# Gating fused into the output-projection stage of a transformer layer, with wider buffers and fuller barriers

**Profiler page.** One profiled execution on the slowest core, in us unless ns is written; L12 is line 12 of the kernel. 1 busy time (PEld: TensorE's weight loads), 2 busy tenths in 40 slices (PEclk: granted clock), 3 DMA queues, 4 the chain that ended last, 5 costly groups with the idle time before them and its releaser, 6 DMA issues.

```text
span 6890.3 us, 55477 instructions; the slowest of 8 cores (6856.7 to 6890.3 us)
## 1 busy us (share of the span) xinstructions
PE 4893.1 (71%) x19860; PEld 1881.6 (27%) x19860; DVE 1625.3 (24%) x2619; ACT 1013.8 (15%) x1675; POOL 373.4 (5%) x381
## 2 busy tenths in 40 slices
PE   0232336637878877452499998999979999899998
PEld 0010112101111112121233343334433443344333
DVE  0011213112222222434222221222212222222222
ACT  0010112314444443000000000000000000000000
POOL 0202202000000000000000000000000000000000
PEclk9666668768888888776699999999989999899999
DMA  9985481994000001232433434343344333533333
GB/s 146 112 114 69 78 107 46 109 113 78 13 13 14 13 13 41 98 122 74 149 132 122 147 135 171 122 147 135 126 168 147 135 126 131 178 140 124 133 122 110
DMA packets 226778, 735.67 MB, mean 107 GB/s; under 512 B 9928, under 2 KB 63304, under 8 KB 223056
## 3 DMA queue, kind: packets, MB, share of 16 engines
q0 software_dynamic: 128288, 585.17, 34.9%
q1 hardware_dynamic: 98224, 146.96, 6.4%
HBM read 805.52 MB, written 172.00 MB: 142 GB/s over the span
## 4 chain that ended last, share of the span: by engine, by line
PE 63%; DVE 12%; DMA 10%; another core or an unknown queue 9%; issue 3%; POOL 2%; ACT 1%; DVEq 0%; SPq 0%; POOLq 0%; ACTq 0%
PE pb L843 15%; PE pb L870 14%; PE pb L923 12%; PE pb L508 5%; PE pb L535 5%; DVE acc L76 4%; PE pb L532 4%; DMA w2h<-s_w2c 3%; DVE rows L76 3%; PE pb L612 3%; PE pb L400 3%; DMA s_qt<-qst 3%; DMA xn2q<-s_xn 1%; POOL xn L76 1%
## 5 line engine op out<-in xcount | busy, mean ns | idle before, releaser
L923 PE MATMUL pb<-ubf,w2h 128*128 128x512 bf16 x4608 | 1078.3, 397 | 184.2 <-DMA w2h<-s_w2c 110.2
L843 PE MATMUL pb<-xe,w1b 128*128 128x512 bf16 x4096 | 970.8, 392 | 83.9 <-DVE acc L76 81.4
L870 PE MATMUL pb<-xe,w3b 128*128 128x512 bf16 x4096 | 889.3, 379 | 0.0
L76 ACT ACTIVATE et<-pb 128x512 bf16<-128x512 f32 x1024 | 612.4, 598 | 848.1 <-PE pb L508 819.1
L400 PE MATMUL pb<-xn,wqbf 128*128 128x512 bf16 x1024 | 264.4, 426 | 601.3 <-ACT qf L76 414.1
L923 PEld LDWEIGHTS pb<-ubf,w2h 128*128 128x128 bf16 x4608 | 467.5, 101 | 789.2 <-issue 295.0
L76 DVE TENSOR_TENSOR ubf<-ubf,pb 128x512 bf16<-128x512 bf16 x288 | 198.0, 688 | 1944.2 <-PE pb L870 1944.2
L76 ACT ACTIVATE ubf<-pb 128x512 bf16<-128x512 f32 x288 | 172.2, 598 | 3016.6 <-PE pb L843 2993.4
L843 PEld LDWEIGHTS pb<-xe,w1b 128*128 128x128 bf16 x4096 | 409.3, 100 | 640.2 <-issue 214.2
L76 DVE SCALAR_TENSOR_TENSOR acc<-pb,acc 128x512 f32<-128x512 f32 x576 | 398.6, 692 | 732.8 <-PE pb L923 680.6
L870 PEld LDWEIGHTS pb<-xe,w3b 128*128 128x128 bf16 x4096 | 400.7, 98 | 483.4
(11 more groups left out here) (90 smaller groups left out, 1930.7 us busy)
## 6 DMA issues: line engine op xcount, KB each, us to landing
w1b<-s_w POOLq DMA_DIRECT2D x36, 4096.0 KB, 15.4
w3b<-s_w POOLq DMA_DIRECT2D x36, 4096.0 KB, 15.5
w2h<-s_w2c POOLq DMA_DIRECT2D x144, 1024.0 KB, 6.7
s_w<-w1t POOLq DMA_DIRECT2D x9, 4096.0 KB, 151.2
s_w<-w3t POOLq DMA_DIRECT2D x9, 4096.0 KB, 148.9
s_w2c<-w2t POOLq DMA_DIRECT2D x9, 4096.0 KB, 215.8
xf<-xt SPq DMA_DIRECT2D x4, 4096.0 KB, 15.0
xfc<-xt SPq DMA_DIRECT2D x4, 4096.0 KB, 20.0
```

The lines of the kernel that those rows point to most:

```text
L76: instr = fn(*a, **k)
L843: mm = nc.tensor.matmul(pb[oc][:, 0:512], w1b[:, dc * HID + oc * 128: dc * HID + (oc + 1) * 128], rhs_buf[:, dc * 512:(dc + 1) * 512], sta ...
L870: mm = nc.tensor.matmul(pb[oc][:, 0:512], w3b[:, dc * HID + oc * 128: dc * HID + (oc + 1) * 128], rhs_buf[:, dc * 512:(dc + 1) * 512], sta ...
L923: mm = nc.tensor.matmul(pb[j][:, 0:512], w2h[buf][:, hc4 * 1024 + j * 128: hc4 * 1024 + (j + 1) * 128], hbf[:, hc * 512:(hc + 1) * 512], s ...
```

**Timings so far.**

| what | value |
|---|---|
| time before, median of 2 runs | 7123.76 us (6911.87 to 7335.64) |
| profiled execution, its own time | 6891.4 us |
| its span (slowest core; others from 6856.7) | 6890.3 us |
| TensorE matmul busy | 4893.1 us (71%) |
| VectorE / ScalarE / GpSimd busy | 1625.3 / 1013.8 / 373.4 us |
| q, k, v projection matmuls (L400), 1024 of one group | 426 ns each |
| mean granted TensorE clock, die 0 / die 1 | 0.847 / 0.849 |
| chain that ended last: PE / DVE / DMA | 63% / 12% / 10% |

**Reference program.**

```python
x = x + _L0_attn_ref(_layernorm(x, axis=-1), wq, bq, wk, bk, wv, bv, wo, bo)
x = x + _L0_ffn_ref(_layernorm(x, axis=-1), gate_w, w1, w2, w3, sw1, sw2, sw3)
...
scores = jax.nn.sigmoid((xt @ gate_w.T).astype(jnp.float32))
top_scores, sel = jax.lax.top_k(scores, K)       # K = 2
...
for e in range(E):                               # E = 8, D = 2048, HID = 1024
    h = jax.nn.silu(routed_x @ w1[e].T) * (routed_x @ w3[e].T)
    out_r = out_r + h @ w2[e].T * m
shared = jax.nn.silu(xt @ sw1.T) * (xt @ sw3.T) @ sw2.T
```

**Patch.** The separate gate stage and its barrier go. The `wo` loop runs five times: turn `tc` does the projection and residual of quarter `tc`, then layernorm, store and gate of quarter `tc - 1`, the gate reading `xn2b` in place. `xfc` has two buffers in place of one. The sigmoid is built from `Exp`, an addition and a reciprocal. In the first stage the statistics use four buffers in place of two, GpSimd subtracts in place, and the first projection group may take its first eight chunks when half of `xn` is there. Barriers also wait for GpSimd and for every DMA counter.

```diff
         def phase_barrier():
             for eng in (TE, SC, VE, SY, GP):
                 eng.wait(cP, cP.n)
                 eng.wait(cA, cA.n)
                 eng.wait(cV, cV.n)
+                eng.wait(cQ, cQ.n)
+                for dctr in all_dma_ctrs:
+                    eng.wait(dctr, dctr.n)
...
-                    spp = dc % 2
-                    if dc >= 2:
-                        VE.wait(cP, p_sq[dc - 2])
+                    spp = dc % 4
+                    if dc >= 4:
+                        VE.wait(cP, p_sq[dc - 4])
...
-                    NQ.tensor_sub(tmpq[tpp][:], xf[:, dc * CT:(dc + 1) * CT], bcm[:])
+                    NQ.tensor_sub(xf[:, dc * CT:(dc + 1) * CT],
+                                  xf[:, dc * CT:(dc + 1) * CT], bcm[:])
...
-                    TE.wait(cQ, q_xn)
+                    TE.wait(cQ, q_xn_half)
...
                     for dc in range(DC):
+                        if dc == DC // 2:
+                            TE.wait(cQ, q_xn)
...
-            for tc in range(4):
+            for tc in range(5):
                 b = tc % 2
...
+                if tc < 4:
+                    SY.wait(cP, aoc_free[b])
+                    lda = ... aoc[b] <- s_ao
+                    SY.wait(d_st[b], xfc_free[b])
+                    ldx = ... xfc[b] <- xt
+                    for oc in range(DC):
+                        ... 16 matmuls, bias, residual as before
+                    v_xmid[tc] = cV.n
+                    ... s_xmid <- xfc[b]
+                if tc >= 1:
+                    v_xn2 = emit_layernorm(xfc[pb_], xn2b, CT, xbt, sqt, tmp1, None)
+                    SY.wait(cV, v_xn2)
+                    st2 = ... s_xn2 <- xn2b
+                    for tt in range(4):
+                        TE.wait(cV, v_xn2)
...
+                        for dc in range(DC):
+                            mm = nc.tensor.matmul(
+                                pb[6][:, 0:8],
+                                xn2b[:, dc * CT + tt * 128:
+                                     dc * CT + (tt + 1) * 128],
+                                gwbf[:, dc * 8:(dc + 1) * 8], ...)
+                        NS.activation(sgt[:, tt * 8:(tt + 1) * 8],
+                                      pb[6][:, 0:8], AF.Exp, scale=-1.0)
+                    NV.tensor_scalar_add(maskt[:], sgt[:], 1.0)
+                    NV.reciprocal(sctm[:], maskt[:])
+                    ... ranking, mask, transpose as before
+                    cb_store = d_cf.inc(nc.sync.dma_start(s_cf[qq], cbsb[:]), 16)
+                    SY.wait(d_cf, cb_store)
+                    ... cft <- s_cf[qq]
-        phase_barrier()
-        with ExitStack() as ph3g:
-            ... gate stage: xn2q <- s_xn2, then the same gate per quarter
```

More of the change, by code:

```diff
@@ L198, in emit_cache @@
                     cache_state["i"] += 1
-        emit_cache(2)
+        all_dma_ctrs = ([d_cn, d_wa, d_wc, d_qs[0], d_qs[1], d_q3, d_cf,
+                         d_qe, d_acc, d_yt, d_w1, d_w3] + d_xf + d_rp +
+                        d_qh + d_ao + d_ac + d_xc + d_st + d_w2)
         def phase_barrier():
@@ L206, in phase_barrier @@
                 eng.wait(cV, cV.n)
-        ln_state = {"stat_free": 0, "bc_free": 0}
+                eng.wait(cQ, cQ.n)
+                for dctr in all_dma_ctrs:
+                    eng.wait(dctr, dctr.n)
+        ln_state = {"stat_free": [], "bc_free": []}
         def emit_layernorm(xsrc, dst_bf, ct, xbt, sqt, tmp1, ld_wait):
@@ L224, in emit_layernorm @@
                 if dc == 0:
-                    TE.wait(cV, ln_state["stat_free"])
+                    for wctr, wval in ln_state["stat_free"]:
+                        TE.wait(wctr, wval)
                 nc.tensor.matmul(pb[6][0:1, 0:ct], onesc[:], xbt[bbb][:, 0:ct],
@@ L242, in emit_layernorm @@
             NV.tensor_sub(v_sl, m2_sl, t_sl)
-            ln_state["stat_free"] = cV.n
+            ln_state["stat_free"] = [(cV, cV.n)]
             SC.wait(cV, cV.n)
@@ L251, in emit_layernorm @@
             TE.wait(cV, v_mrb)
-            TE.wait(cV, ln_state["bc_free"])
+            for wctr, wval in ln_state["bc_free"]:
+                TE.wait(wctr, wval)
             nc.tensor.matmul(pb[4][:, 0:ct], onesr[:], rowsb[0:1, 0:ct],
@@ L264, in emit_layernorm @@
                                             tmp1[bbb][:, 0:ct], pb[5][:, 0:ct])
-            ln_state["bc_free"] = cV.n
+            ln_state["bc_free"] = [(cV, cV.n)]
             return cV.n
@@ L279, in build_program @@
             rp = [e1(nc.sbuf_tensor("rp0", [128, 4 * CT], F32))]
-            xbt = [e1(nc.sbuf_tensor(f"xbt{i}", [128, CT], BF16)) for i in range(2)]
-            sqt = [e1(nc.sbuf_tensor(f"sqt{i}", [128, CT], BF16)) for i in range(2)]
+            xbt = [e1(nc.sbuf_tensor(f"xbt{i}", [128, CT], BF16)) for i in range(4)]
+            sqt = [e1(nc.sbuf_tensor(f"sqt{i}", [128, CT], BF16)) for i in range(4)]
             xn = [e1(nc.sbuf_tensor(f"xn{i}", [128, DC * CT], BF16)) for i in range(2)]
@@ L284, in build_program @@
             bcr = e1(nc.sbuf_tensor("bcr", [128, CT], F32))
-            tmpq = [e1(nc.sbuf_tensor(f"tmpq{i}", [128, CT], F32)) for i in range(2)]
             qst = [e1(nc.sbuf_tensor(f"qst{i}", [128, CT], BF16)) for i in range(2)]
@@ L357, in build_program @@
                 TE.wait(cV, v_mrb)
-                TE.wait(cA, ln_state["bc_free"])
+                for wctr, wval in ln_state["bc_free"]:
+                    TE.wait(wctr, wval)
                 nc.tensor.matmul(pb[4][:, 0:ct], onesr[:], rowsb[0:1, 0:ct],
@@ L368, in build_program @@
                 NS.copy(bcr[:], pb[5][:, 0:ct])
-                ln_state["bc_free"] = cA.n
+                ln_state["bc_free"] = [(cA, cA.n)]
                 a_bc = cA.n
@@ L373, in build_program @@
                 GP.wait(cP, xn_free[xpar])
+                q_xn_half = 0
                 for dc in range(DC):
-                    tpp = dc % 2
-                    NQ.tensor_sub(tmpq[tpp][:], xf[:, dc * CT:(dc + 1) * CT], bcm[:])
+                    NQ.tensor_sub(xf[:, dc * CT:(dc + 1) * CT],
+                                  xf[:, dc * CT:(dc + 1) * CT], bcm[:])
                     NQ.tensor_mul(xn[xpar][:, dc * CT:(dc + 1) * CT],
-                                  tmpq[tpp][:], bcr[:])
+                                  xf[:, dc * CT:(dc + 1) * CT], bcr[:])
+                    if dc == DC // 2 - 1:
+                        q_xn_half = cQ.n
                 q_xn = cQ.n
@@ L566, in build_program @@
         kv_scope.close()
-        xmid_store = [0] * 8
-        xn2_store = [0] * 8
         phase_barrier()
@@ L574, in build_program @@
             aoc = [e3(nc.sbuf_tensor(f"aoc{i}", [128, DC * CT], BF16)) for i in range(2)]
-            xfc = [e3(nc.sbuf_tensor(f"xfc{i}", [128, DC * CT], F32)) for i in range(1)]
+            xfc = [e3(nc.sbuf_tensor(f"xfc{i}", [128, DC * CT], F32)) for i in range(2)]
             xbt = [e3(nc.sbuf_tensor(f"xbt2_{i}", [128, CT], BF16)) for i in range(2)]
@@ L580, in build_program @@
             att = [e3(nc.sbuf_tensor(f"att{i}", [128, CT], F32)) for i in range(2)]
+            sctm = e3(nc.sbuf_tensor("sctm", [128, 32], F32))
+            sgt = e3(nc.sbuf_tensor("sgt", [128, 32], F32))
+            rank = e3(nc.sbuf_tensor("rank", [128, 32], F32))
+            maskt = e3(nc.sbuf_tensor("maskt", [128, 32], F32))
+            cbf32 = e3(nc.sbuf_tensor("cbf32", [128, 32], F32))
+            cbsb = e3(nc.sbuf_tensor("cbsb", [32, 128], BF16))
+            gate_state = {"cb_free": 0, "sctm_free": 0, "g_bank_a": 0}
             aoc_free = [0, 0]
@@ L586, in build_program @@
             xn2_free = 0
-            ln_state["stat_free"] = cV.n
-            ln_state["bc_free"] = cV.n
+            v_xmid = [0] * 4
+            ln_state["stat_free"] = [(cV, cV.n)]
+            ln_state["bc_free"] = [(cV, cV.n)]
             SY.wait(d_ao[0], ao_store_all[0])
             SY.wait(d_ao[1], ao_store_all[1])
-            for tc in range(4):
+            for tc in range(5):
                 b = tc % 2
[L594 to L650, removed]
@@ L651, in build_program @@
-        wo_scope.close()
-        phase_barrier()
-        with ExitStack() as ph3g:
[L655 to L693, removed]
-                                                pb[6][:, 0:8], AF.Sigmoid)
-                    g_bank_free = cA.n
-                xq_free = cP.n
-                a_sc = cA.n
-                VE.wait(cA, a_sc)
-                NV.memset(rank[:], 0.0)
-                for j in range(8):
-                    for tt in range(4):
-                        if j < 7:
-                            NV.scalar_tensor_tensor(
-                                rank[:, tt * 8 + j + 1: tt * 8 + 8],
-                                sctm[:, tt * 8 + j + 1: tt * 8 + 8],
-                                sctm[:, tt * 8 + j: tt * 8 + j + 1],
-                                rank[:, tt * 8 + j + 1: tt * 8 + 8],
-                                ALU.is_le, ALU.add)
```

(155 more changed lines are left out.)

**Forecast.** The prediction saw the change acting where one engine waits for another in turn. It took 40 + 12 + 6 = 58 us off 6891 to 6912 us, giving some 6840 us, with a range of 6785 to 6895 us.

**After the run.** Change in run time: -1.6%.

The changed kernel is faster: the ratio to the kernel before is 0.984 (95% interval 0.978 to 0.990). It takes 6812.0 to 6818.1 us (median 6813.6), the kernel before 6896.6 to 6920.1 us (median 6912.8), 99 us between the medians. The profiled executions took 6891.4 us before and 6814.7 us after, with spans of 6890.3 and 6813.7 us.

The account below looks back on a forecast made before the run.

Parts of the forecast that it names:

- the trip through DRAM: Between `wo` and gate: the 7.50 us store the gate waited for and four loads of some 8.15 us go, 40 us together.
- unhindered `aoc` loads: `wo` stage: two or three `aoc` loads no longer meet the `xn2b` store, 10.55 instead of 15.3 us; 12 us in the sum.
- No overlap: `wo` loop: two buffers give little overlap, as TensorE and VectorE run in program order and SyncE doesn't prefetch `aoc`.
- early matmuls and fewer stalls: First stage: eight matmuls a quarter freed early, 3.4 us, and some statistics stalls; 5 to 10 us, 6 in the sum.
- The barriers: Wider barriers wait for transfers already done; before the first one the DMA share had fallen to 0.09; no term in the sum.
- the sum: Whole kernel: 40 + 12 + 6 = 58 us off 6891 to 6912 us, or some 6840 us.
- The feared fall behind a gate: `wo` stage: two projections behind a gate run at the lower clock, each 57.5 us doubling; 115 us more, for 6955 us.
- the expert stage: After the gate: the experts, over half of the span, are untouched by the change.

**Why the prediction was right, and what it missed.**

The measured outcome has two causes. The larger is the fusion of the gate into the `wo` stage, with the fuller barrier behind it: from the first `aoc` load to the first expert matmul the kernel took 690.2 us before and 629.0 us after, 61.2 us less. The smaller is the removal of two weight conversions ahead of the first loads: taken out alone from the kernel before, it brought the time from 6905.7 to 6883.2 us. No run takes the fusion alone; its share is read from what left the chain, below. That the conversions have no part in it is shown: without them ahead, the kernel before still took 645.9 us from the first `aoc` load to the last gate store, and with them back ahead, the changed kernel took 591.9 us.

**The `wo` and gate stages.** The prediction was 40 us from the trip through DRAM and 12 us from unhindered `aoc` loads, 52 us together. Measured are 47.7 us up to the last gate store (646.0 to 598.3 us). The trip went as said: the store that was waited for (7.50 us) and four loads (8.15, 8.37, 8.08 and 8.29 us) stand in the chain before, 40.4 us together, and not in the chain after. The `aoc` loads were over-sized: the four took 56.5 us before (10.55 + 15.28 + 15.39 + 15.24) and take 49.5 us (9.35 + 22.03 + 10.13 + 7.94), 7 us less, since the second now runs beside the 4 MB store of `s_xmid` and takes 22.03 us. The two make 47.4 of the 47.7 us, so almost nothing is left for the second `xfc` buffer and the sigmoid built from `Exp`.

**No overlap.** The prediction said that the two-buffer loop would not hide the layernorm, because TensorE and VectorE run in program order, the next projection stands behind the gate's transpose, and the load of its `aoc` behind the gate's small store on SyncE. The trace shows it: the load is issued 1.9 us after that store, at 2894.49 us, and 90 us pass between the end of one projection (2814.9 us) and the start of the next (2904.8 us).

**The first stage.** This step failed. The prediction counted 5 to 10 us for early matmuls and fewer stalls, and overlooked the removed call. The edits that it did count are worth some 2 us: with that call alone removed from the kernel before, the first stage took 1141.9 us, after the whole change 1139.6 us. The call is what moved it: VectorE waited 151.0 us for the first tokens `xf` before and 63.7 us after. It took 73.9 us off the first stage, and attention gave back 53.0 us, because the two conversions were only moved there. VectorE waited 54.0 us longer for stores of `s_ao` behind the conversions. Left are 20.9 us. The first tokens come 87 us earlier, but the last conversion still ends at 1575 us (1569 us before), and until then attention runs at 38 us for a chunk of 512 queries in place of 20 us. With three conversions left out from the kernel after, they ended at 1448 us and attention fell from 1525.5 to 1457.4 us, which shows that the backlog of conversions sets its length. It isn't the load of the DMA engines as such: from 1575 to 1629 us they are as full with the load of the `wo` weights, and a chunk takes 20 us.

**The barriers.** The prediction held them for free, since all transfers they wait for are done. At the first one that is so: from the last projection to the first load of attention 4.8 us pass before (1213.5 to 1218.35 us) and 5.1 us after (1139.6 to 1144.7 us). At the last one the wait is a gain that the sum didn't have: it holds back the weight loads until the gate's result has landed, and the first expert matmul comes 30.7 us after the last gate store in place of 44.2 us. With that one wait removed it came after 40.5 us again. So the step that took every transfer to have landed failed here: this one was under way, and waiting for it paid.

**The clock.** The feared fall behind a gate didn't come: those projections took 57.33 and 57.75 us against 57.5 us before, at a granted clock of 0.96 and 0.95, though it was 0.60 in the 89 us ahead of the first of them.

**The sum.** 58 us were predicted; the profiled spans differ by 76.6 us and the medians by 99 us. The stages explain 76.6 us. Against the sum, the first stage with attention gave 20.9 us in place of 6, the last barrier 13.5 us in place of none, the `aoc` loads 7 us in place of 12, and the expert stage took 5.5 us more in place of none. Of the further 22.5 us, 21.4 are the distance of the profiled execution of before (6891.4 us) from the median (6912.8 us); no stage was found for them. The time fell inside the range, but by luck in part: the sum had three terms wrong, and the largest of the errors was an edit that it didn't see.

**What to carry to other kernels.**

Look for the transfers that nobody waits for: background copies issued ahead of the first loads held these up by 87 us here, but moving them elsewhere gains only what they don't cost there; 53 of 74 us came back. Look at the size of their packets too, though no run here changed it: a small store beside packets of 32 KB took 76.5 us at the median, and beside packets of 4 KB, with the engines as full, under 10 us. When two engines issue loads after a barrier, see to it that the load needed first is issued first: a wait that looks like a cost was worth 10 to 14 us. A loop that is rotated to overlap two stages overlaps nothing while each engine's own order still runs one stage after the other; check the order on each engine and on the queue that issues the loads.

**What the runs showed of the hardware.**

A 128 KB store that lands in 1.8 us at the median took up to 82 us in the first stage and up to 115 us in attention while the conversions filled the DMA engines, though it is issued from another engine. The Trainium skill says as much in "DMA: Bandwidth & Descriptors", section "Issuing engines are not separate DMA queues": queues of different issuing engines work on the same 16 DMA engines, and no run here speaks against it.

What such a store pays differed with the packets beside it. Between 1200 and 1500 us of the changed kernel the two queues moved 1122 packets each, those of the conversions 32 KB and 4.7 us, and a chunk, with one store of eight packets for each engine, took 37.7 us. Between 1580 and 1620 us the other queue's packets had 4 KB and 0.4 us, the engines were as busy (a share of 1.02 and 1.03 against 1.00), and the stores landed in 8.4 to 9.3 us.
